# Silu of the last gates as a / (1 + exp(-a)), split between ScalarE and VectorE

## What was changed

ScalarE's two operations of a gate (a copy to bf16, then Silu) become one, `exp(-a)` from the bf16 copy into the f32 buffer. VectorE makes the bf16 copy in the step before, and in the step after it adds 1, takes the reciprocal in place and multiplies by the copy. The gates move from steps 250, 257, 264, 271 to 256, 261, 266, 271. The load of the next batch's sum waits for the product of the batch before (`gate_step`, three counts a batch), where it waited for the bf16 copy.

```diff
--- before.py
+++ after.py
@@ -52,7 +52,7 @@
 LIST_TURN = (51, 69, 88, 115, 139, 153, 185, 211)
 UNIT0, UNIT_STEPS = 60, 12
 FRONT_AT = (24, 25, 32, 33, 41)
-GATES_AT = (250, 257, 264, 271)
+GATES_AT = (256, 261, 266, 271)
 TURN, UP, DOWN = 0, 3, 8
 WINDOW = 2 * UNIT_STEPS
 SLOTS = 12
@@ -448,7 +448,7 @@
 
                 if b % 2 == 0:
                     sp.wait_ge(S(f"scattered{b // 2}"), 64 * E)
-                sp.wait_ge(S("acc_bf_ready"), b)
+                sp.wait_ge(S("gate_step"), 3 * b)
                 sp.dma_start(acc_tok.rearrange("p (k d) -> p k d", k=NBLK),
                              acc_dram[b * T:(b + 1) * T].rearrange("(k p) d -> p k d", p=P)).then_inc(S("acc_loaded"), 16)
 
@@ -648,7 +648,7 @@
             def finish(b):
 
                 pool.wait_ge(S("s1_ready"), 2 * b + 2)
-                pool.wait_ge(S("silu_ready"), b + 1)
+                pool.wait_ge(S("gate_step"), 3 * b + 3)
                 gp.tensor_tensor(s1[:, b], s1[:, b], silu_bf, ALU.mult).then_inc(S("sg1_ready"), 1)
                 pool.wait_ge(S("sg1_ready"), b + 1)
                 xb = x_all[:, b].rearrange("p k d -> p (k d)")
@@ -1020,13 +1020,10 @@
                 A(hid[:, 2 * q2:2 * q2 + 2].rearrange("p q c -> p (q c)"), banks(bank, 2),
                   ACT.Gelu_apprx_tanh).then_inc(S("hid_ready"), 1)
 
-            def gates(b):
-                act.wait_ge(S("acc_loaded"), 16 * b + 16)
-                A(acc_bf, acc_tok, ACT.Copy).then_inc(S("acc_bf_ready"), 1)
+            def gate_exp(b):
+
                 act.wait_ge(S("acc_bf_ready"), b + 1)
-                if b:
-                    act.wait_ge(S("sg1_ready"), b)
-                A(silu_bf, acc_bf, ACT.Silu).then_inc(S("silu_ready"), 1)
+                A(acc_tok, acc_bf, ACT.Exp, scale=-1.0).then_inc(S("gate_exp"), 1)
 
             keep_xnT(0)
             keep_qk(0, 2)
@@ -1065,7 +1062,7 @@
                 if r >= 67 and (r - 67) % 64 == 0:
                     keep_attT((r - 67) // 64)
                 if s in GATES_AT:
-                    gates(GATES_AT.index(s))
+                    gate_exp(GATES_AT.index(s))
 
         @block.vector
         def _(dve):
@@ -1540,11 +1537,27 @@
                                 b_.rearrange("p (k d) -> p k d", k=NBLK // 2), over(b_o[:], 1, NBLK // 2),
                                 ALU.add).then_inc(S("s1_ready"), 1)
 
+            def keep_acc(b):
+
+                dve.wait_ge(S("acc_loaded"), 16 * b + 16)
+                V.tensor_scalar(acc_bf, acc_tok, 1.0, None, ALU.mult).then_inc(S("acc_bf_ready"), 1)
+
+            def gates(b):
+
+                dve.wait_ge(S("gate_exp"), b + 1)
+                V.tensor_scalar(acc_tok, acc_tok, 1.0, None, ALU.add).then_inc(S("gate_step"), 1)
+                dve.wait_ge(S("gate_step"), 3 * b + 1)
+                V.reciprocal(acc_tok, acc_tok).then_inc(S("gate_step"), 1)
+                dve.wait_ge(S("gate_step"), 3 * b + 2)
+                if b:
+                    dve.wait_ge(S("sg1_ready"), b)
+                V.tensor_tensor(silu_bf, acc_bf, acc_tok, ALU.mult).then_inc(S("gate_step"), 1)
+
             def finish(c):
 
                 b = B - 1
                 keep_s1(b, c)
-                dve.wait_ge(S("silu_ready"), b + 1)
+                dve.wait_ge(S("gate_step"), 3 * b + 3)
                 dve.wait_ge(S("s1_ready"), 2 * b + c + 1)
                 V.tensor_tensor(s1[:, b, cols[c]], s1[:, b, cols[c]], silu_bf[:, cols[c]], ALU.mult).then_inc(S("vector_step"), 1)
                 dve.wait_ge(S("vector_step"), 18 + c)
@@ -1577,6 +1590,8 @@
                     try_bit(s + BITS_AHEAD)
                 if s == SPLIT:
                     split()
+                if s - 1 in GATES_AT:
+                    gates(GATES_AT.index(s - 1))
                 feed(s, 1)
                 if quarter >= 0:
                     one_hots(e, quarter, 0)
@@ -1584,6 +1599,8 @@
                 if quarter >= 0:
                     one_hots(e, quarter, 1)
                 feed(s, SLOTS - 2)
+                if s + 1 in GATES_AT:
+                    keep_acc(GATES_AT.index(s + 1))
                 if piece == DOWN:
                     weigh(u, s)
                 if list_at(s) >= 0:
```

## The computation

```python
xn = _layernorm(x, axis=-1)
s = _L1_attn_ref(xn, ...)                      # 4 batches, 16 heads of 8, softmax over 1024 keys
g = _silu(_L1_ffn_ref(xn, gate_w, w1, w2))     # top-k tokens per expert, gelu MLP, weighted scatter-add,
                                               # whose result is rounded: out.astype(jnp.bfloat16)
x = x + s * g
```

## The kernel as it stood

| | |
|---|---|
| median of 3 runs | 1698.05 us (1697.68 to 1699.03) |
| the profiled execution, its own time | 1697.25 us |
| its span in the profile | 1695.4 us |
| TensorE matmul busy | 1399.1 us, 83% |
| VectorE busy | 1349.3 us, 80% |
| ScalarE busy | 1001.8 us, 59% |
| GpSimd busy | 697.6 us, 41% |
| mean granted TensorE clock | 0.917 |

### Profiler output for the unedited kernel

The page is one execution under the profiler, slowest core; times in us unless marked ns, Lnnn a source line. Parts: engine busy times, 40 slices in busy tenths (PEclk is TensorE's granted clock), DMA queues, the critical chain, the costliest instruction groups (busy, mean ns, idle before and its releaser), DMA issues.

```text
span 1695.4 us, 21156 instructions
## 1 busy us (share of the span) xinstructions
PE 1399.1 (83%) x7736; PEld 581.4 (34%) x7736; DVE 1349.3 (80%) x2170; ACT 1001.8 (59%) x1253; POOL 697.6 (41%) x425
## 2 busy tenths in 40 slices
PE   4778978967967885778888898998999998999866
PEld 2544544434434453222223233323333232333211
DVE  7599899899989997988887777878877878787711
ACT  5256755775685640036576656665666667566686
POOL 0399389868449612014112246131256222221220
PEclk9699999989989985569899999999999999999978
DMA  8354455245134324002102104111214121210120
GB/s 273 114 170 143 148 177 177 68 164 169 68 113 174 112 66 124 2 20 86 46 9 45 33 7 120 27 27 31 45 14 119 33 46 13 45 33 11 17 72 17
DMA packets 76291, 134.71 MB, mean 79 GB/s; under 512 B 10806, under 2 KB 44598, under 8 KB 76086
## 3 DMA queue, kind: packets, MB, share of 16 engines
q1 hardware_dynamic: 61596, 116.57, 21.8%
q0 software_dynamic: 14592, 16.79, 5.5%
HBM read 107.51 MB, written 32.11 MB: 82 GB/s over the span
## 4 chain that ended last, share of the span: by engine, by line
PE 41%; DVE 29%; issue 13%; ACT 12%; POOL 3%; DMA 1%; SPq 0%; DVEq 0%; POOLq 0%; ACTq 0%
DVE top L1485 12%; PE ps L2010 10%; PE ps L1988 7%; ACT big L991 6%; DVE h_ring L1149 6%; PE ps L1998 4%; PE ps L2059 4%; PE ps L2069 3%; DVE hc_ring L1156 3%; POOL h_ring L506 2%; PE ps L1837 2%; DVE places L1465 2%; PE ps L1723 1%; PE ps L1662 1%; PE ps L1714 1%
## 5 line engine op out<-in xcount | busy, mean ns | idle before, releaser
L1485 DVE TENSOR_REDUCE top<-ps 128x1 f32<-128x512 f32 x1024 | 646.4, 683 | 188.8 <-PE ps L1988 185.4
L991 ACT ACTIVATE big<-ps 128x1024 f32<-128x1024 f32 x512 | 493.7, 1027 | 313.7 <-PE ps L1998 312.0
L506 POOL TENSOR_TENSOR h_ring<-dtx,b_ring 128x1024 f32<-128x1024 f32 x128 | 305.3, 2404 | 175.6 <-DVE y L1248 79.3
L1988 PE MATMUL ps<-k_op,q_op 48*128 48x512 bf16 x1024 | 279.3, 413 | 73.6 <-DVE top L1485 68.0
L1149 DVE TENSOR_TENSOR_SCAN h_ring<-ps,h_ring 128x1024 f32<-128x1024 f32 x128 | 289.6, 2279 | 15.6 <-POOL h_ring L506 10.7
L2010 PE MATMUL ps<-big,v_grp 128*32 128x512 f32 x2048 | 289.6, 639 | 4.7 <-ACT o_T L999 4.0
L643 POOL DMA_INDIRECT acc_dram<-y_out,row x64 | 100.7, 1573 | 422.0 <-DVE y_out L1531 382.1
L1998 PE MATMUL ps<-q_op,k_op 51*128 51x512 bf16 x1024 | 206.6, 403 | 53.7 <-ACT big L991 38.6
L1988 PEld LDWEIGHTS ps<-k_op,q_op 48*128 48x128 bf16 x1024 | 66.3, 94 | 389.5 <-DVE top L1485 318.4
L714 ACT ACTIVATE ps<-dt_,a_neg 128x1024 f32<-128x1024 f32 x128 | 143.0, 1127 | 86.7 <-DVE h_ring L1149 84.2
L1723 PE MATMUL ps<-hc_ring,ident 128*128 128x512 f32 x384 | 182.9, 601 | 0.0
(11 more groups left out here) (232 smaller groups left out, 1615.3 us busy)
## 6 DMA issues: line engine op xcount, KB each, us to landing
b_ring<-b_dram SPq DMA_DIRECT2D x128, 512.0 KB, 3.9
q_op<-ops_dram SPq DMA_DIRECT2D x32, 192.0 KB, 3.6
k_op<-ops_dram SPq DMA_DIRECT2D x32, 192.0 KB, 4.6
ops_dram<-qk_parts SPq DMA_DIRECT2D x7, 768.0 KB, 3.5
w<-in_w POOLq DMA_DIRECT2D x16, 256.0 KB, 3.7
ops_dram<-qk_parts SPq DMA_DIRECT2D x7, 512.0 KB, 4.5
x_all<-in_x SPq DMA_DIRECT2D x4, 512.0 KB, 6.4
xn_all<-slots_dram SPq DMA_DIRECT2D x4, 512.0 KB, 6.1
```

Source lines behind the costliest of these rows:

```text
L506: nc.gpsimd.tensor_tensor(h_sb[i], dtx[:, h], b_sb[i], ALU.mult).then_inc(S("bx_ready"), 1)
L991: A(big[r % 2][:, 2 * pair:2 * pair + 2].rearrange("p j c -> p (j c)"), banks(bank, 2), ACT.Exp, scale=HD ** -0.5).then_inc(S("exp_done"), 1)
L1485: V.tensor_reduce(top2[:, c, h * NBLK + k:h * NBLK + k + 1], b_, AX_X, ALU.max).then_inc(S("top_done"), 1)
L1988: M(bank("top_done", n + 1), q_op[r, o, k * P:(k + 1) * P], k_op[r, o, cols[c]], start=True, stop=True).then_inc(S("s_ps"), 1)
```

## Timing with the edit

Run time went down by 0.63%.

The kernel after takes 1687.32 us (median of 4 runs, 1686.95 to 1688.79) beside 1697.99 us before: 10.7 us less, a ratio of 0.9937 with a 95% interval of 0.9925 to 0.995. The profiled execution took 1686.95 us, its span is 1685.1 us.

A forecast was written before the change was run, and what follows sets the result against it. It took ScalarE's attention exponentials to set the pace, the chain of waits running through them and every gate. 29.3 - 4.2 - 10.8 - 2.2 - 2 = 10 us saved, so 1688 us, range 1681 to 1694.

The forecast's parts named there:

- What the gates cost before: Four old gates on ScalarE: 4 x (4.77 + 2.2) + 1.4 us of waiting for a load = 29.3 us.
- 2.2 us of slow clock: Six exponentials after a gate take 7.88 us where undisturbed ones take 5.68, the granted clock being 0.75 there.
- The two table loads: Part of the 4.77 us an old gate keeps ScalarE from the exponentials, with its conversion and Silu.
- The price of the reciprocal: In each gate's loop: 6.5 ns for each further element, an estimated 6.6 us for 1024.
- a forecast of 1674: Some 1674 us for the kernel, were the reciprocal as quick as a product.
- The loop and its waits: Loop of 13.6 us against about 10 us of steps; ScalarE waits some 3.6 us at three gates, 10.8 us.
- the clock's loss: Slow clock after the new gates: costs 2.2 us after the last, hidden in the loop in between.
- the 2 us: Added for VectorE operations held up by GpSimd and by the division queued before them.

## Afterwards

### Why the prediction was right

The prediction was 1688 us, 10 us less than before; it is 1687.32 us, 10.7 us less. The main cause of the outcome: a gate takes ScalarE 1.06 us instead of 4.77 us in a stretch where its exponentials set the end, and more than half of what that could free is taken back by a loop (load, conversion, exponential, addition, reciprocal, product, and only then the next load into the same buffer) with a reciprocal of 6.55 us and a load of 3.9 to 5.2 us in it, for which ScalarE waits 5.29, 2.03 and 3.05 us. With the reciprocal left out the kernel takes 1673.51 us, with the loads taken out of the loop and the reciprocals kept 1676.97 us.

- **What the gates cost before.** The prediction counted 4.77 us for each gate on ScalarE and 2.2 us of slow clock behind it (six exponentials that wait for TensorE, whose granted clock was 0.75 there), with one wait for a load 29.3 us in all. With no loop in the way (reciprocal left out) the kernel is 24.3 us faster than before and still has four exponentials of 1.06 us or a little more, 4.3 us: 28.6 us, of which about 1 us belongs to the moved slots. The 2.2 us stand in the trace of the kernel before behind the last three gates (1.27 or 1.28 and 0.90 us of waiting for TensorE each time); the first gate lay among the last maxima, where its share cannot be read off. It is ScalarE's time and not the new slots: with only the slots moved the kernel took 1695.3 us, 2.5 us less (0.8 to 4.1 by the interval), and with the new operations on the old slots 1688.4 us.
- **The two table loads.** They were half of the gate, 2 x 1.28 us. The last gate of the kernel before:

```profile
1663.27 1.09 ACT L1025 ACTIVATE places<-places 128x1024 bf16<-128x1024 f32 x1
1664.38 1.28 ACT L1029 ACT_TABLE_LOAD   x1
1665.67 1.06 ACT L1029 ACTIVATE places<-places 128x1024 bf16<-128x1024 bf16 x1
1666.75 1.28 ACT L991 ACT_TABLE_LOAD   x1
```

The Trainium skill, "ScalarE: Activation LUTs", section "What ACT_TABLE_LOAD costs", gives 1283 ns for the load, which these rows agree with, and a drain of about 1.38 us with every switch, which they do not show: between a gate's instructions lie 0.01 to 0.02 us, and the whole is 4.77 us. The measurement decides.

- **The price of the reciprocal.** It was read from the trace's small ones, 248 ns for 16 elements and 352 ns for 32, as 6.6 us for 1024. Measured: 6.55 us, four times within 2 ns. This one reading makes the difference between a forecast of 1674 and one of 1688 us.
- **The loop and its waits.** Predicted: 13.6 us from one exponential's end to the next one's start and 2 us over the three loops for disturbances, 42.8 us where the attention's steps need only about 30. Measured: 14.85, 13.87 and 14.02 us, 42.7 us in sum, where the kernel without the reciprocal needs 29.6. As waits for a gate only 10.37 us of the difference show, since ScalarE also waited 3.0 us for TensorE inside the second and third loop: the granted clock was 0.56 from 1626 to 1636 us, after the first wait. That the clock's loss is hidden in the loop between gates and shows only after the last one, 2.2 us, is what the timeline has: 7.86 us for six exponentials that take 5.68 us undisturbed.
- **What the 2 us were.** The prediction put 2 us down for disturbances in the loops, and here its reason was only partly right. It named VectorE's operations held up by GpSimd and a division queued ahead. The division before the first addition cost 0.3 us and one conversion took 1.22 us instead of 0.69; the larger part, 1.7 us, were two loads that landed after 5.23 and 4.68 us instead of 4.1. The second of these shared the DMA engines with the store of a finished batch, issued 0.4 us behind it; for the first no other traffic of size is in the trace, and its cause stays open.
- **How exact the agreement is.** That the time was hit within 0.7 us is partly luck. The same exponential ahead of the gates starts between 1591.5 and 1594.6 us in the six profiled executions, where no edit has acted yet, and the amount put down for disturbances was right for a reason that was mostly another.

That the loop is what takes back the gain, and not VectorE's load as such, was tested both ways: shortening the loop by the reciprocal (6.55 us) gained 13.6 us more, shortening it by the load (about 4.6 us) gained 10.1 us more with VectorE as busy as before. Where VectorE still had maxima to take, the same reciprocal was dear: with the gates on the old slots ScalarE stood still for 8.50 us behind the first one, which used up what the shorter waits at the other three (2.3 us in all, instead of 10.4) gave back: 1688.4 us.

### What to carry to other kernels

When work is moved from the engine that sets the pace to an idle one, count the new round trip with everything that shares its buffer, the next load included, and compare it with the steps between two uses; here ScalarE was busy for 1.06 us a gate, but the round trip took 14 us in a space of 10. Read the price of an operation's kind from small instances at two sizes: the slope, 6.5 ns an element between 16 and 32 elements, foretold 6.6 us for 1024 (measured: 6.55), where an addition of the same tile took 0.69 us. If such a loop turns out too long, a second buffer that lets the load go ahead can be worth nearly as much as the slow operation's whole time: 10.1 us here, where leaving out the reciprocal gained 13.6.

### What the runs showed of the hardware that was not expected

A conversion of 128x1024 from f32 to bf16 on VectorE took 0.69 us alone, 1.22 us when it overlapped the end of GpSimd's work, and 2.42 us when it began 0.27 us after GpSimd's multiplication of the same size (with the loads taken out of the loop). This is not a slower rate but a wait until GpSimd is done. In the four kernels with the new gates, eight conversions and additions of VectorE (one tensor and a constant, 128x1024) began while a multiplication or addition of GpSimd was running, over 0.1 us before its end; they took 0.73 to 2.42 us, and each ended 0.54 or 0.55 us after that end. When VectorE began first it was GpSimd that took longer, 2.65 us for a multiplication that otherwise took 2.11 to 2.14:

```profile
1648.50 0.69 DVE L1549 TENSOR_SCALAR places<-places 128x1024 bf16<-128x1024 f32 x1
```

```profile
1648.54 2.65 POOL L656 TENSOR_TENSOR s<-s,places 128x1024 f32<-128x1024 f32 x1 [8.54 <-DVE places L1560]
```

The Trainium skill, "GPSIMD Engine Reference", in the table of section "1. Specifications", names the SBUF interfaces that GpSimd shares with VectorE, contended by VectorE's instructions in a two-port mode or with two SBUF inputs. That there is contention the rows agree with; in which mode the conversion ran no run shows.

The reciprocal did not suffer so: with the loads taken out of the loop, two of the four ran beside GpSimd's addition for over 2 us and still took 6.55 us. Those two additions took 2.69 and 2.70 us instead of 2.34 to 2.37, and each time one of the short VectorE operations above was still running in their first 0.5 us.
